# One branch on the last flag around the rest of TensorE's program

**Profile.** How to read it: one execution, slowest core, us unless ns; L and a number is a source line. 1 busy time by engine, 2 the same in 40 slices (tenths; PEclk the granted TensorE clock), 3 DMA queues, 4 the chain that set the end, 5 groups by cost and what they waited for, 6 DMA issues and landing times.

```text
span 374.6 us, 4879 instructions
## 1 busy us (share of the span) xinstructions
PE 364.7 (97%) x1797; PEld 306.8 (82%) x1797; DVE 176.9 (47%) x406; ACT 149.3 (40%) x252; POOL 28.5 (8%) x50
## 2 busy tenths in 40 slices
PE   8898999999999999999998999999999999999996
PEld 5676888888898888888888888888889888888886
DVE  2747652334565745234564665232456563232324
ACT  3678766593134632262130653235113473122120
POOL 7300031000100022000010004000010000000000
PEclk9999999999999999999999999999999999999999
DMA  7989998981411000000141000000000100000001
GB/s 260 335 288 366 380 401 281 317 274 70 173 40 46 3 2 2 2 0 3 59 139 60 2 1 3 0 2 3 2 0 30 32 3 2 2 2 2 2 2 58
DMA packets 10499, 34.15 MB, mean 91 GB/s; under 512 B 1522, under 2 KB 4468, under 8 KB 10100
## 3 DMA queue, kind: packets, MB, share of 16 engines
q1 hardware_dynamic: 10448, 33.45, 24.9%
q10 hardware_dynamic: 4, 0.00, 0.0%
HBM read 31.34 MB, written 13.63 MB: 120 GB/s over the span
## 4 chain that ended last, share of the span: by engine, by line
PE 93%; issue 2%; ACT 1%; DVE 1%; POOL 1%; DMA 1%; DVEq 0%; ACTq 0%
PE ring L928 62%; PE ring L907 14%; PE ring L947 8%; PE att L858 2%; PE att L877 2%; PE att L848 1%; DMA mask<-in_mask 1%; ACT scaled L391 1%; PE ring L1073 1%; ACT gate L468 1%; PE att L866 1%; PE ring L1055 0%; ACT h_hi L458 0%; PE ring L1092 0%; POOL rstd L338 0%
## 5 line engine op out<-in xcount | busy, mean ns | idle before, releaser
L928 PE MATMUL ring<-h_hi,weights 128*128 128x512 f32 x512 | 201.5, 394 | 0.1
L928 PE MATMUL ring<-h_lo,weights 128*128 128x512 f32 x512 | 199.5, 390 | 0.0
L928 PEld LDWEIGHTS ring<-h_hi,weights 128*128 128x128 f32 x512 | 96.2, 188 | 19.9 <-issue 0.2
L928 PEld LDWEIGHTS ring<-h_lo,weights 128*128 128x128 f32 x512 | 96.2, 188 | 19.7
L480 ACT ACTIVATE act<-ring,scales 128x512 f32<-128x512 f32 x64 | 44.1, 689 | 155.8 <-PE ring L928 155.8
L716 DVE CAST h_hi<-act 128x512 fp32r<-128x512 f32 x64 | 27.3, 427 | 147.9 <-ACT act L480 134.1
L610 DVE TENSOR_TENSOR h_lo<-act,h_hi 128x512 fp32r<-128x512 f32 x96 | 66.2, 689 | 2.6
L907 PE MATMUL ring<-xn_hi,weights 128*128 128x512 f32 x112 | 43.7, 390 | 1.5 <-issue 1.5
L907 PE MATMUL ring<-xn_lo,weights 128*128 128x512 f32 x112 | 43.6, 389 | 0.0
L468 ACT ACTIVATE gate<-ring,scales 128x512 f32<-128x512 f32 x32 | 22.1, 690 | 37.6 <-PE ring L907 37.6
L703 DVE SCALAR_TENSOR_TENSOR act<-ring,scales,gate 128x512 f32<-128x512 f32 x32 | 24.0, 751 | 21.5 <-PE ring L907 17.0
(11 more groups left out here) (119 smaller groups left out, 243.5 us busy)
## 6 DMA issues: line engine op xcount, KB each, us to landing
weights_staged<-in_weights SPq DMA_DIRECT2D x22, 512.0 KB, 7.0
weights<-weights_staged SPq DMA_DIRECT2D x22, 512.0 KB, 5.6
x_in<-in_x SPq DMA_DIRECT2D x8, 256.0 KB, 2.9
ctx_cols<-in_ctx_cols SPq DMA_DIRECT2D x8, 256.0 KB, 4.3
ctx_rows<-in_ctx_rows SPq DMA_DIRECT2D x4, 512.0 KB, 6.3
out_dram<-residual SPq DMA_DIRECT2D x16, 128.0 KB, 2.2
mask<-in_mask SPq DMA_DIRECT2D x3, 256.0 KB
gate<-in_weights SPq DMA_DIRECT2D x1, 512.0 KB, 5.2
```

The costliest lines, as they stand in the source:

```text
L928: ins = nc.tensor.matmul(bank[:], w, part[:, k].bitcast(dt), start=(k == 0 and part is h_hi[src]), stop=(k == HC - 1 and part is h_lo[src]))
```

**Timings so far.**

| | before |
|---|---|
| median of 3 runs | 376.17 us (375.77 to 377.38) |
| the profiled execution's own time | 376.71 us |
| its span in the profile | 374.6 us |
| TensorE matmul busy | 364.7 us (97%), 1797 instructions |
| VectorE busy | 176.9 us (47%) |
| ScalarE busy | 149.3 us (40%) |
| granted TensorE clock | 1.00 in every stretch |
| share of the chain of waits: PE, issue | 93%, 2% |

**Task.**

```python
# x, ctx: (8, 256, 256) float32; mask: (8, 256)
def ffn(x):                       # _tlin(x, w, s) = einsum('bsi,oi->bso', x, w) * s
    h = silu(_tlin(x, w1_w, w1_s)) * _tlin(x, w2_w, w2_s)     # 256 -> 1024
    h = gelu(_tlin(h, h1_w, h1_s))                            # 1024 -> 1024
    h = gelu(_tlin(h, h2_w, h2_s))                            # 1024 -> 1024
    return _tlin(h, w3_w, w3_s)                               # 1024 -> 256

def reference(x, ctx, mask, ...):
    x = x + attention(layernorm(x), ctx, ctx, mask)           # causal and key mask, softmax
    return x + ffn(layernorm(x))
```

**Patch.** All of TensorE's program behind the wait for flag `LAST` in the first tile stands in one branch: the rest of the first tile and the three other tiles, attention included. The type comes down as the argument `dt`. The products and their order are the same.

```diff
@@ -1011,35 +1011,38 @@
                 pe.wait_ge(flag_ready, LAST + 1)
                 for b in range(PAIR):
                     attend(1, b)
-                hid2(LAST, 5, 6, 7)
+                segment(LAST, all_tested)
+
+            def all_tested(dt):
+
+                hidden(0, 1, (5, 6, 7), dt)
                 turn_rows(1, 1, xn_turned)
-                segment(LAST, lambda dt: down(0, dt))
-
-            def tile(t, more=True):
-                def hidden_segment(layer, span):
-                    segment(LAST, lambda dt: hidden(t, layer, range(*span), dt))
-
-                segment(LAST, lambda dt: gate_and_up(t, range(HC // 2), dt))
-                segment(LAST, lambda dt: gate_and_up(t, range(HC // 2, HC), dt))
-                hidden_segment(0, (0, 3))
-                hidden_segment(0, (3, 5))
+                down(0, dt)
+                for t in range(1, TILES - 1):
+                    tile(t, dt)
+                tile(TILES - 1, dt, more=False)
+
+            def tile(t, dt, more=True):
+
+                gate_and_up(t, range(HC), dt)
+                hidden(t, 0, range(0, 5), dt)
                 if more:
                     turn_rows(t + 1, 0, q_turned)
-                hidden_segment(0, (5, 8))
+                hidden(t, 0, range(5, 8), dt)
                 if more:
                     scores(t + 1)
-                hidden_segment(1, (0, 3))
+                hidden(t, 1, range(0, 3), dt)
                 if more:
                     for b in range(PAIR):
                         turn_probs(t + 1, b)
-                hidden_segment(1, (3, 5))
+                hidden(t, 1, range(3, 5), dt)
                 if more:
                     for b in range(PAIR):
                         attend(t + 1, b)
-                hidden_segment(1, (5, 8))
+                hidden(t, 1, range(5, 8), dt)
                 if more:
                     turn_rows(t + 1, 1, xn_turned)
-                segment(LAST, lambda dt: down(t, dt))
+                down(t, dt)
 
             def stay_busy(n):
 
@@ -1133,9 +1136,6 @@
             first_turn_xn(0)
             stay_busy(3)
             first_tile()
-            for t in range(1, TILES - 1):
-                tile(t)
-            tile(TILES - 1, more=False)
 
 
 def kernel(**inputs):
```

**Effect.** The edit hardly moved the run time (-0.47%).

| | before | after |
|---|---|---|
| median of 20 runs | 376.99 us (375.22 to 378.62) | 375.35 us (373.29 to 378.00) |
| the profiled execution's own time | 376.71 us | 375.61 us |
| its span | 374.6 us | 373.5 us |
| instructions | 4879 | 4739 |
| instruction packets of 16 KB (q8), whole span | 39 | 21 |

The ratio is 0.9953, with a 95% interval of 0.9933 to 0.9972: by the ratio 1.77 us less, between 1.1 and 2.5 us (the medians are 1.64 us apart). The 140 instructions that are gone are five for each of the 28 branches.

The account below looks back on a forecast made before the run. The prediction took TensorE as the bound from about 60 to 371.6 us. It took 1.09 us of idle time off 376.17 us, giving 375.08 us, and said 375.2 us as the stall may move; range 374.2 to 376.6 us.

Parts of the forecast that it names:

- TensorE alone sets the time behind 60 us: From about 60 to 371.6 us TensorE is the bottleneck, its products nearly without a break; the change acts on its program alone.
- a branch costs nothing as a rule: On TensorE, branches hide under queued products: 0.2267 us per hidden product across five branches, 0.2268 us across one.
- the one idle time: TensorE's 1.09 us of "issue" between the second tile's down product and third tile's gate and up products, read as late instructions.
- The sum: Whole kernel: the 1.09 us idle time taken as saved, 376.17 - 1.09 = 375.08 us.
- the 0.5% that was given a chance of 0.80: Whole kernel: time within 0.5% of before, chance 0.80; faster by more 0.12, slower by more 0.08.
- The way to the other side: TensorE's straight program of some 11 packets stalls 1.09 us per refill, adding 12 us, near 387 us; slower by over 0.5%: 0.08.
- The allowance that the stall might move rather than go: The 1.09 us stall at the third tile's start may reappear elsewhere, so 375.2 us was forecast instead of 375.08 us.

**Why the prediction was right.**

The main cause of the measured gain is one late packet of instructions, at the start of the third tile. Before, the jump over the `F32` down products landed one TensorE instruction ahead of the border of a 16 KB packet; the packet behind that border was asked for at about the time of the jump, and the next product came 1.2 us late, of which the profile shows 1.09 us as idle time. With 28 of 29 branches gone, no jump lands there. That it is the place of the border and not the branch was shown by moving the border with 30 products that are never executed: with all branches kept, the kernel took 0.9957 (0.9936 to 0.9979) of its time before, beside 0.9953 (0.9933 to 0.9972) for the change. And with the border put at the landing at the start of all three later tiles, again by products that are never executed, it took 1.0112 (1.0079 to 1.0146). With about four and six products between landing and border the delay at the border shrank to 1.12 and 0.31 us, with twelve it was gone.

Point by point:

- That TensorE alone sets the time behind 60 us held: its 256 hidden products of the last tile take 58.03 us before and after, and what TensorE was given back came out of the end one for one (TensorE's last product ended at 371.61 us before, at 370.44 us after).
- That a branch costs nothing as a rule held. With all branches kept and the one landing moved, the stretch from the first tile's down products to the last product took 263.91 us, and 263.91 us with the change. With the 29 reads of the flag kept and nothing branching on them the kernel took 0.9952 (0.9928 to 0.9976).
- That the one idle time was instructions come late, and not the wait for the flag or its read, held. The weight load of the first product had run at 201.85 us, and the product came at 203.22 us. The reason given for it was thinner than what the runs showed: "right behind a jump" holds for 28 other places too, none of which stalled. Two things had to meet, a landing a few products ahead of a border (six still stalled, twelve did not), and short products queued ahead of it. With three landings at a border among hidden products of 0.227 us there was no stall at all: the late packet started 3.0 to 3.1 us ahead of the landing's product. Behind down products of 0.12 us it started 0.25 to 1.2 us ahead, and three landings at a border cost 1.8 to 2.1 us each.
- The sum, 1.09 us saved, is the term that was too small. The idle time of that one execution understates its own delay: a down product is drawn 0.28 us long but the next one starts 0.12 us behind it, and the late product started 1.37 us behind the last down product, 1.25 us too late; from the last down product to the first hidden one the difference is 1.23 us. The timed runs give 1.77 us (1.1 to 2.5). Both kernels have a group of lower times, 375.22 to 375.77 us (6 of 20) before and 373.29 to 373.62 us (7 of 20) after, and the medians of these groups are 1.8 us apart too. The same landing at three places cost 1.8 to 2.1 us each. So the packet in the profiled execution of before seems to have been a quick one; how the stall is spread over the executions of before was not measured, and the 0.5 us between 1.23 and 1.77 us is inside the interval.
- That 375.2 us was forecast and 375.35 us measured is in part luck. The forecast started from a median of three runs, 376.17 us, that was 0.82 us below the median of twenty, and took off 0.97 us where the ratio gives 1.77 us; the two errors nearly cancel. The ratio of 0.9953 is also only just inside the 0.5% that was given a chance of 0.80.
- The way to the other side, a stall of 1.09 us at each refill of the straight program, 12 us in all, fell: from 102 us to 360 us 11 packets come, about one every 26 us, and TensorE has no wait there. The kernel before could have told as much, with 34 packets behind 60 us and one stall.
- The allowance that the stall might move rather than go was not needed in this layout. It was sound, though: where it stands is a matter of the layout alone.

The Trainium skill (Runtime: NRT & Kernel Launch, Instruction fetch mechanics) has the instructions refilled in 16 KiB blocks of 256, the next one fetched while the current one runs, and says that a taken branch whose target is not in the window must wait for its block. The runs agree on the blocks: 39 packets with 0.64 MB, and with 128 products of two instructions each, never executed, put in ahead of it, the stall stood at the same instruction as before. The trace adds that the target need not be outside: in the kernel before, the first instruction at the target ran at once, and the one behind it was late.

**What to carry to other kernels.**

When an engine that sets the time shows a lone idle time of one or two us put down to "issue", look at what ran just behind the idle time's start: a weight load without its product means that the next instruction had not come. Then count where the jumps land against the borders of the packets. A kernel that keeps its branches can gain the same by a few instructions that are never executed, but an edit ahead of the place can bring the stall back, up to three times over here (4.2 us, 1.1%); one branch around the whole takes the landings away. The branches between hidden products of 0.227 us cost nothing here, even with three of them at a border, and need no work.

**What the runs showed of the hardware.**

- A packet of 16 KB took 0.9 to 1.7 us of its queue's time, and where TensorE stood waiting for one, the product ran 1.3 to 1.6 us behind its end. Two packets that were wanted one right behind the other started 3.6 to 4.7 us apart (200.86 and 204.45 us before; 110.69 and 115.41 us with three landings behind down products).
- Skipped code is fetched too where a jump leaves out less than a packet or two: with 30, 179 or 366 products added that are never executed, the whole span had 40, 41 and 42 packets, about the size that I count for TensorE's program in each. A longer jump leaves packets out: with one branch, whose `F32` side is some 20 packets by my count, the span had 21.
- Among hidden products of 0.227 us such a late packet did not show at all; among down products of 0.12 us it showed with up to 2.1 us. The late packet started 3.0 to 3.1 us ahead of the landing's product in the first case and 0.25 to 1.2 us in the second. That TensorE's sequencer is ahead by a number of instructions and not by a time fits this; the number was not measured.
- Code that is never executed moved the time of a kernel by 1.7% between its best and its worst layout (0.9940 and 1.0112 of before), with the same instructions executed in the same order.
